# One scan of 1024 columns per state in place of four of 256, in the Mamba stage of a small vision tower

## The chip, the cores and the metric

One core of a Trainium2 chip. The metric is the device time of one execution in microseconds; three runs of the kernel before are shown by their median. Engines: PE is TensorE (matmuls and transposes, with weight loads, PEld, beside them), DVE is VectorE, ACT is ScalarE, POOL is GpSimd, SP is SyncE.

## The reference, cut to what matters

Eight sequences of 257 tokens of width 256 (a class token and 256 generated tokens) go through a Mamba block and then through a mixture of eight experts. The part that the change touches is the recurrence:

```python
dA = exp(dt[t, d] * A[d, n])                    # A = -exp(A_log), d < 512 channels, n < 16 states
dBx = dt[t, d] * B[t, n] * xc[t, d]
def step(h, inp):                                # over the tokens t, h starts at 0
    h = dA_t * h + dBx_t
    y_t = einsum('bdn,bn->bd', h, C_t)
```

The class token is the same for all eight sequences, so its state after one step (`h0`, 512 x 16) is computed once, and each sequence's recurrence over its 256 tokens starts from it.

## The kernel before

Three stages follow each other: "states" (the generated tokens' kernel and the class token), "mamba" (the stage of the change) and "experts".

In "mamba", time is laid out as 8 sequences (g) by NS = 16 states (n): 128 steps. Channels are KD = 4 blocks (k) of 128 partitions, tokens are GT = 256 columns, or CH = 2 blocks of 128. Each engine runs the same hand-written order, `steps` (L580): in step (g, n) it calls `scan` for state n of sequence g, then `finish` for a part of the output work of sequence g-1, then `project` for a part of the input work of sequence g+1. Which turn n holds which part is the table `TURNS` (L567). Sequences 1 to 6 run in a hardware loop, the first and the last beside it; before the first step, the whole of `project` runs once for sequence 0. Engines are tied only by semaphores; each waits in its own program order.

One state goes through these operations:
- POOL, `bx_of` (L694): bx = dtx transposed (tokens on partitions) times B, two instructions of 512 columns, two steps ahead, four buffers.
- PE, `to_channels` (L1027): eight 128x128 transposes of bx into a pair of PSUM banks (1024 columns, block k in columns 256k to 256k+255), two pairs in turn. It waits for the scan of two states earlier, half by half.
- ACT, `da_of` (L788): da = exp(neg_a * dt), four instructions of 256 columns, one step ahead, four buffers. Bank pair and da are signalled by half (two blocks k each).
- DVE, `scan_of` (L918): four `tensor_tensor_scan` of 256 columns, h = da * h + bx, each starting from the column h0[:, k, n], into hs (two buffers).
- PE, `to_time` (L1040): eight transposes of hs into banks 4 and 5, one bank for each token block c. Bank 4 must have been read by the accumulation of the state before.
- DVE, `add_of` (L931): yt[c] += bank * C, 512 columns. For c = 0 it is done for each state but the first, for c = 1 for the even ones; the odd ones of c = 1 go over ACT (`cy_of`, L799) and POOL (`yp_of`, L705).

DVE's step is scan n, add n-1, then finish and project. PE's step is to_time(n-1), to_channels(n+1), then finish and project: transposes of yt (turn 1), the output projection (4), and for the next sequence the transposes of xn (1), xin0, xin1, z0, z1 (2 to 5), xd (5), dtv0, dtv1 (6, 7), bc (9) and the transposes of dtx (12, 13). On DVE: yg (1, 2), xn (1), conv (3, 4), o and ln2 (5), stats3 (7), xt (8), fix (L976, turn 9), dt (L980, turn 10). On POOL: relv (L746) after fix in turn 9, dtx (L749) in turn 11. ACT moves dtx's transposes (dtxt0, dtxt1, L880) in turns 12 and 13; POOL's bx_of for the next sequence waits for them.

Of the kernel before, what the change touches and what calls it, by code (L numbers as in the profile page):

```python
# [19 lines left out]
ALU = mybir.AluOpType  # L20
# [3 lines left out]
P = 128  # L24
# [24 lines left out]
def vit_tower_kernel(nc, x, s4, cls, w_in, dpar, dtw_row, w_xp, w_out, ln_rows, w_g, c_fc, c_proj,  # L49
                     ident_in, tri_in, iota_in, tok_in, out):  # L50
    ctx = ExitStack()
    with ctx:
# [455 lines left out]
        with stage:  # L508
            def sa(name, shape, dt=F32):
# [25 lines left out]
            da = sa("da", [P, 4, KD, GT])  # L535
            hs = sa("hs", [P, 2, KD, GT])
# [19 lines left out]
             bt_ready, da_ready, scanned, ht_ready, y0_added, y1_added, cy_ready, yp_added, merged, tu_ready, tu_dve,  # L556
# [4 lines left out]
                "bt_ready da_ready scanned ht_ready y0_added y1_added cy_ready yp_added merged tu_ready tu_dve "  # L561
# [6 lines left out]
                pool=dict(rstdp=1, tap0=(3, 4), one_u=9, rel=9, dtx=11, merge=1, gate=3, rstd2=6, h1=6, rstd3=7),  # L568
                act=dict(xnt=1, xin=(2, 4), silu=(5, 5), xd=6, dtv=(7, 8), u=8, lnw=9, dtxt=(12, 13), xtt=9, logit=10),
# [107 lines left out]
            def _(pool):  # L677
                turn = TURNS["pool"]
                g_ = nc.gpsimd
                g_.memset(xin[:, :, 0:TAPS - 1], 0.0).then_inc(edge_ready, 1)  # L680

# [12 lines left out]
                def bx_of(g, s, n):  # L694

                    it = g * NS + n
                    wait(pool, bt_ready, 2 * (it - 3))
# [24 lines left out]
                def project(g, s, n):  # L722
# [24 lines left out]
                    if n == turn["dtx"]:  # L747
                        pool.wait_ge(dt_ready, g + 1)
                        g_.tensor_tensor(dtx[:, :, :], dt[:, s, :, :], xc[:, s, :, :], ALU.mult).then_inc(dtx_ready, 1)  # L749

# [33 lines left out]
            def _(act):  # L784
# [3 lines left out]
                def da_of(g, s, n):  # L788
                    it = g * NS + n
                    if n == 0:  # L790
                        act.wait_ge(dt_ready, g + 1)
                    for k in range(KD):
                        if k % 2 == 0:
                            wait(act, scanned, 2 * (it - 4) + k // 2 + 1)
                        ins = a(da[:, n % 4, k, :], dt[:, s, k, :], ACT.Exp, scale=neg_a[:, k, n:n + 1])  # L795
                        if k % 2:
                            ins.then_inc(da_ready, 1)
# [28 lines left out]
                def project(g, s, n):  # L826
# [44 lines left out]
                    if n == turn["lnw"]:  # L871
# [3 lines left out]
                        a(lw[:, :, :], ww[:, :, :], ACT.Ln).then_inc(lnw_ready, 1)  # L875
                    for c in range(2):
# [23 lines left out]
            def _(dve):  # L900
# [16 lines left out]

                def scan_of(g, s, n):  # L918
                    it = g * NS + n
                    wait(dve, ht_ready, 2 * (it - 1))  # L920
                    for k in range(KD):
                        if k % 2 == 0:
                            dve.wait_ge(bt_ready, 2 * it + k // 2 + 1)
                            dve.wait_ge(da_ready, 2 * it + k // 2 + 1)
                        ins = v.tensor_tensor_scan(hs[:, n % 2, k, :], da[:, n % 4, k, :],  # L925
                                                   bank[2 * (n % 2) + k // 2][:, (k % 2) * GT:(k % 2 + 1) * GT],
                                                   h0[:, k, n:n + 1], ALU.mult, ALU.add)
                        if k % 2:
                            ins.then_inc(scanned, 1)
# [13 lines left out]
                def scan(g, s, n, first, last):  # L943
                    scan_of(g, s, n)
                    if n >= 1:
# [70 lines left out]
                def flush(g, s, front):  # L1016
                    if not front:
# [5 lines left out]
            def _(pe):  # L1023
# [3 lines left out]
                def to_channels(g, s, n):  # L1027
                    it = g * NS + n
                    pe.wait_ge(bx_ready, CH * (it + 1))
                    for kk in range(2):  # L1030
                        b = bank[2 * (n % 2) + kk]
                        wait(pe, scanned, 2 * (it - 2) + kk + 1)
                        for i in range(2):
                            for c in range(CH):
                                k = 2 * kk + i
                                last = nc.tensor.transpose(b[:, i * GT + c * P:i * GT + (c + 1) * P],  # L1036
                                                           bx[:, n % 4, c, k * P:(k + 1) * P], ident[:, :])
# [632 lines left out]
```

## Time and profile before

| | |
|---|---|
| median of 3 runs | 1089.93 us (1089.67 to 1091.38) |
| the profiled execution's own time | 1092.51 us |
| its span, first to last instruction | 1090.7 us |
| mean granted TensorE clock | 0.871 |
| busy share of the span | PE 72%, PEld 65%, DVE 78%, ACT 45%, POOL 60% |

The profile is of one execution. Busy shares are over the whole span, though its stages have different limits; a stretch (a window of the span) tells more. A matmul's end is modelled. The granted clock is the share of full speed that TensorE was allowed: 1.0 is 2.4 GHz, 0.5 is 1.2 GHz. In the timeline a row gives start, duration, engine, line, operation, output<-input, and in brackets the engine's idle time before it with what ended it; xN merges N instructions of one kind, and the duration is then from the first's start to the last's end. In the groups of instructions a row gives line, engine, operation, output<-input with shapes, xcount, then busy time and mean nanoseconds of one, then the engine's idle time just before them and what ended it. Idle time of an engine that doesn't set the pace costs nothing.

### The profile page before, as it was taken

Reading aid. Unit: us, or ns where it says so; the run is one execution under the profiler, and the core shown is the slowest. Engines: PE = TensorE matmul, PEld = TensorE weight load, DVE = VectorE, ACT = ScalarE, POOL = GpSimd, SP = SyncE. Lnnn points to the kernel's source line nnn. Section 1 sums busy time; section 2 is a strip of 40 time slices with the busy share of each in tenths; the row PEclk is TensorE's granted clock in tenths of the full one; section 3 lists DMA queues with packets and bytes.
Section 4 is the critical chain, followed back from the end, with each engine's and each line's share of the span. In section 5 each row is a group of like instructions: output and inputs, shape, how many; then the busy total and the mean of one; then the engine's idle time right before and its main releaser. Section 6 shows DMA issues by size and latency. Waiting matters only on the chain. (4 is left out here: it accounts for less than half of the span.)

```text
span 1090.7 us, 18861 instructions
## 1 busy us (share of the span) xinstructions
PE 783.9 (72%) x5998; PEld 706.3 (65%) x5998; DVE 847.0 (78%) x1480; ACT 492.9 (45%) x1116; POOL 657.3 (60%) x710
## 2 busy tenths in 40 slices
PE   0554637778687697788787866663259999999997
PEld 0544426566676576667666755652149999999997
DVE  7995239999999999999999999892855565465652
ACT  2101247655656565566656666440014443244431
POOL 4862145665766848658657667643163767677673
PEclk9995669898898897987988989896559999999999
DMA  4001100000001001001010010000223332432310
GB/s 135 11 31 44 37 0 29 1 1 30 20 2 49 2 10 38 1 20 29 4 47 4 1 40 1 11 11 10 87 84 108 85 119 86 129 117 92 118 46 24
DMA packets 36563, 46.68 MB, mean 43 GB/s; under 512 B 14118, under 2 KB 27324, under 8 KB 36226
## 3 DMA queue, kind: packets, MB, share of 16 engines
q1 hardware_dynamic: 29570, 33.07, 9.4%
q0 software_dynamic: 6912, 12.66, 3.9%
q8 instruction: 36, 0.59, 0.2%
q14 instruction: 45, 0.37, 0.1%
HBM read 33.57 MB, written 11.81 MB: 42 GB/s over the span
## 5 line engine op out<-in xcount | busy, mean ns | idle before, releaser
L925 DVE TENSOR_TENSOR_SCAN hs<-da,h,bank 128x256 f32<-128x256 f32 x512 | 339.0, 721 | 10.9 <-PE bank L1036 8.9
L1052 PE MATMUL bank<-ident,hs 128*128 128x128 f32 x1024 | 164.5, 308 | 119.5 <-DVE yt L940 115.4
L1052 PEld LDWEIGHTS bank<-ident,hs 128*128 128x128 f32 x1024 | 131.0, 158 | 150.9 <-DVE hs L925 126.8
L795 ACT ACTIVATE da<-dt,neg_a 128x256 f32<-128x256 f32 x512 | 215.0, 504 | 1.1 <-issue 1.0
L702 POOL TENSOR_SCALAR bx<-dtxt,bc 128x512 f32<-128x512 f32 x256 | 186.1, 745 | 14.4 <-ACT dtxt L880 11.3
L1036 PE MATMUL bank<-ident,bx 128*128 128x128 f32 x1024 | 161.0, 310 | 5.6 <-POOL bx L702 5.6
L1588 PE MATMUL bank<-w2s,hts 128*112 128x256 f32 x1152 | 140.0, 281 | 12.0 <-DVE hts L1442 10.6
L1036 PEld LDWEIGHTS bank<-ident,bx 128*128 128x128 f32 x1024 | 142.2, 164 | 7.7 <-issue 4.2
L1588 PEld LDWEIGHTS bank<-w2s,hts 128*112 128x112 f32 x1152 | 135.4, 175 | 14.0 <-issue 14.0
L940 DVE SCALAR_TENSOR_TENSOR yt<-bank,bc,yt 128x512 f32<-128x512 f32 x176 | 123.4, 726 | 2.0 <-PE bank L1052 2.0
L1577 PE MATMUL bank<-xes,w1s 128*128 128x322 f32 (+1 forms) x768 | 118.0, 315 | 1.2 <-DVE xes L1421 1.2
L1577 PEld LDWEIGHTS bank<-xes,w1s 128*128 128x128 f32 x768 | 116.8, 193 | 1.5 <-issue 1.5
L814 ACT ACTIVATE cy<-bank,bc 128x512 f32<-128x512 f32 x56 | 38.5, 687 | 136.9 <-PE bank L1052 136.6
L1442 DVE TENSOR_TENSOR hts<-ht,hts 128x322 fp32r<-128x322 f32 (+1 forms) x128 | 75.5, 621 | 31.6 <-ACT ht L1292 31.1
L710 POOL TENSOR_TENSOR yp<-yp,cy 128x512 f32<-128x512 f32 x56 | 71.5, 1277 | 46.4 <-ACT cy L814 46.4
L1453 DVE SCALAR_TENSOR_TENSOR eo<-bank,wslot,acc 112x256 f32<-112x256 f32 x48 | 23.1, 482 | 93.5 <-PE bank L1588 90.1
L1519 POOL DMA_INDIRECT out<-eo,idx x48 | 50.8, 1057 | 66.0 <-DVE eo L1453 56.4
L1291 ACT ACTIVATE hts<-bank 128x322 fp32r<-128x322 f32 (+1 forms) x128 | 56.4, 440 | 62.1 <-PE bank L1577 47.5
L1506 POOL DMA_INDIRECT xr<-xt_scr,idx x48 | 50.8, 1057 | 34.2 <-issue 33.6
L1086 PE MATMUL bank<-xnt,win 128*128 128x256 f32 x256 | 67.1, 409 | 3.1 <-ACT xin L841 1.8
L1513 POOL DMA_INDIRECT acc<-out,idx x48 | 60.0, 1249 | 13.5 <-issue 13.5
L1279 ACT ACTIVATE xes<-bank 128x336 fp32r<-128x336 f32 x32 | 12.9, 450 | 120.6 <-PE bank L1563 120.4
(230 smaller groups left out, 1193.4 us busy)
## 6 DMA issues: line engine op xcount, KB each, us to landing
w<-in_c_fc SPq DMA_DIRECT2D x8, 1024.0 KB, 5.2
w<-in_c_proj SPq DMA_DIRECT2D x8, 1024.0 KB, 6.0
k_scr<-k_sb SPq DMA_DIRECT2D x8, 256.0 KB, 2.1
k_in<-k_scr SPq DMA_DIRECT2D x64, 32.0 KB, 2.2
x_res<-xn SPq DMA_DIRECT2D x8, 256.0 KB, 2.3
k_res<-k_in SPq DMA_DIRECT2D x8, 256.0 KB, 2.3
out<-h SPq DMA_DIRECT2D x8, 256.0 KB, 2.3
xt_scr<-xt SPq DMA_DIRECT2D x8, 256.0 KB, 2.3
```

Of the source, the lines that this page charges most:

```text
L702: g_.tensor_scalar(bx[:, n % 4, c, :], dtxt[:, s, c, :], bc[:, s, c, n + 1:n + 2], 1.0, ALU.mult, ALU.mult).then_inc(bx_ready, 1)
L710: g_.tensor_tensor(yp[:, s, :], yp[:, s, :], cy[:, i % 2, :], ALU.add).then_inc(yp_added, 1)
L795: ins = a(da[:, n % 4, k, :], dt[:, s, k, :], ACT.Exp, scale=neg_a[:, k, n:n + 1])
L925: ins = v.tensor_tensor_scan(hs[:, n % 2, k, :], da[:, n % 4, k, :], bank[2 * (n % 2) + k // 2][:, (k % 2) * GT:(k % 2 + 1) * GT], h0[:, k ...
L940: v.scalar_tensor_tensor(yt[:, s, c, :], bank[4 + c][:, :], scale, yt[:, s, c, :], ALU.mult, ALU.add)\
L1036: last = nc.tensor.transpose(b[:, i * GT + c * P:i * GT + (c + 1) * P], bx[:, n % 4, c, k * P:(k + 1) * P], ident[:, :])
L1052: last = nc.tensor.transpose(bank[4 + c][:, k * P:(k + 1) * P], hs[:, n % 2, k, c * P:(c + 1) * P], ident[:, :])
L1086: last = mm(P_BANK[:, i * GT:(i + 1) * GT], win[:, j, cols], xnt[:, j, :], start=(j == 0), stop=(j == KL - 1))
L1442: v.tensor_tensor(hts[:, 1, f, HALVES[h]], ht[:, i % 4, 0:n], hts[:, 0, f, HALVES[h]], ALU.subtract)\
L1513: g.indirect_dma_start(acc[:, m, :], None, out_rows, at(e, m), bounds_check=T - 1, oob_is_err=False).then_inc(acc_in, 16)
L1577: last = mm(bank[2 + i % 4][:, 0:n], w1s[:, w, j, f * P:(f + 1) * P], xes[:, x, j, HALVES[h]], start=(step == 0), stop=(step == len(produc ...
L1588: product = mm(bank[6 + m % 2][0:SLOT_P, 0:L], hts[:, x, f, m * SLOT_P:(m + 1) * SLOT_P], w2s[:, w, f, :], start=(step == 0), stop=(step = ...
```

## The change

The four scans of a state become one over all 1024 columns. A scan would carry the state from block k into block k+1, so column 0 of each block of da is zero (set once by a memset; ACT's exp now writes columns 1 to 255). What the first token needs of the class token's state, exp(neg_a * dt[0]) * h0, is added to the first input of each block in PSUM: a DVE instruction of four columns (`start_of`), issued directly after the scan of the state before. The products `edge` for the 16 states of a sequence are computed once a sequence: a product on POOL (turn 11), an exp on ACT (turn 12), a product on POOL (turn 13), 64 columns each. PE's step now has to_channels(n+1) ahead of to_time(n-1). Bank pairs, da and scans are signalled once a state instead of once a half, so all counts halve. In the long list of semaphores (left out) there are five new ones.

```diff
--- before.py
+++ after.py
@@ -533,6 +533,9 @@
             rstd = [sa(f"rstd{i}", [P, CH]) for i in range(2)]
             bx = sa("bx", [P, 4, CH, DI])
             da = sa("da", [P, 4, KD, GT])
+            e_in = sa("e_in", [P, KD, NS])
+            e_out = sa("e_out", [P, KD, NS])
+            edge = sa("edge", [P, 2, KD, NS])
             hs = sa("hs", [P, 2, KD, GT])
             yt = sa("yt", [P, 2, CH, DI])
             yp = sa("yp", [P, 2, DI])
@@ -553,20 +556,20 @@
 
...
             rstd_step = [rstdp_step, rstdt_step]
             DVE_P_STEPS, DVE_T_STEPS = 5, 2
 
             TURNS = dict(
-                pool=dict(rstdp=1, tap0=(3, 4), one_u=9, rel=9, dtx=11, merge=1, gate=3, rstd2=6, h1=6, rstd3=7),
-                act=dict(xnt=1, xin=(2, 4), silu=(5, 5), xd=6, dtv=(7, 8), u=8, lnw=9, dtxt=(12, 13), xtt=9, logit=10),
+                pool=dict(rstdp=1, tap0=(3, 4), one_u=9, rel=9, dtx=11, edge=13, merge=1, gate=3, rstd2=6, h1=6, rstd3=7),
+                act=dict(xnt=1, xin=(2, 4), silu=(5, 5), xd=6, dtv=(7, 8), u=8, lnw=9, edge=12, dtxt=(12, 13), xtt=9, logit=10),
                 dve=dict(stats1=0, xn=1, conv=(3, 4), fix=9, dt=10, yg=(1, 2), o=5, ln2=5, stats3=7, xt=8),
                 pe=dict(xnt=1, inproj=(2, 3, 4, 5), xd=5, dtv=(6, 7), bc=9, dtxt=(12, 13), ygt=(1, 1), out=4, xtt=9, logit=10))
             NY1, NYP = NS // 2, NS // 2 - 1
@@ -678,6 +681,7 @@
                 turn = TURNS["pool"]
                 g_ = nc.gpsimd
                 g_.memset(xin[:, :, 0:TAPS - 1], 0.0).then_inc(edge_ready, 1)
+                g_.memset(da[:, :, :, 0:1], 0.0).then_inc(da_edge, 1)
 
                 def chained(ins, count):
 
@@ -694,7 +698,7 @@
                 def bx_of(g, s, n):
 
                     it = g * NS + n
-                    wait(pool, bt_ready, 2 * (it - 3))
+                    wait(pool, bt_ready, it - 3)
                     if n == 0:
                         pool.wait_ge(pu_took, NPU * (g + 1))
                     apart(pool)
@@ -747,6 +751,11 @@
                     if n == turn["dtx"]:
                         pool.wait_ge(dt_ready, g + 1)
                         g_.tensor_tensor(dtx[:, :, :], dt[:, s, :, :], xc[:, s, :, :], ALU.mult).then_inc(dtx_ready, 1)
+                        g_.tensor_tensor(e_in[:, :, :], neg_a[:, :, :], dt[:, s, :, 0:1].broadcast_to([P, KD, NS]), ALU.mult).then_inc(e_prod, 1)
+                    if n == turn["edge"]:
+
+                        pool.wait_ge(e_exp, g + 1)
+                        g_.tensor_tensor(edge[:, s, :, :], e_out[:, :, :], h0[:, :, :], ALU.mult).then_inc(e_ready, 1)
 
                 def finish(g, s, n):
                     if n == turn["merge"]:
@@ -790,11 +799,10 @@
                     if n == 0:
                         act.wait_ge(dt_ready, g + 1)
                     for k in range(KD):
-                        if k % 2 == 0:
-                            wait(act, scanned, 2 * (it - 4) + k // 2 + 1)
-                        ins = a(da[:, n % 4, k, :], dt[:, s, k, :], ACT.Exp, scale=neg_a[:, k, n:n + 1])
-                        if k % 2:
-                            ins.then_inc(da_ready, 1)
+                        if k == 0:
+                            wait(act, scanned, it - 3)
+                        ins = a(da[:, n % 4, k, 1:GT], dt[:, s, k, 1:GT], ACT.Exp, scale=neg_a[:, k, n:n + 1])
+                    ins.then_inc(da_ready, 1)
 
                 def cy_of(g, s, n):
 
@@ -873,6 +881,9 @@
                         a(bc[:, s, :, :], P_BANK[:, 0:CH * XD].rearrange("p (c m) -> p c m", c=CH), ACT.Copy).then_inc(pu_took, 1)
                         act.wait_ge(one_u_ready, g + 1)
                         a(lw[:, :, :], ww[:, :, :], ACT.Ln).then_inc(lnw_ready, 1)
+                    if n == turn["edge"]:
+                        act.wait_ge(e_prod, g + 1)
+                        a(e_out[:, :, :], e_in[:, :, :], ACT.Exp).then_inc(e_exp, 1)
                     for c in range(2):
                         if n != turn["dtxt"][c]:
                             continue
@@ -915,18 +926,22 @@
                     return v.tensor_scalar(dst[:, c, :], src[:, c, :], mv[which][:, c, 0:1], rstd[which][:, c:c + 1],
                                            ALU.subtract, ALU.mult)
 
+                def start_of(g, s, n):
+
+                    it = g * NS + n
+                    if n == 0:
+                        dve.wait_ge(e_ready, g + 1)
+                    dve.wait_ge(bt_ready, it + 1)
+                    first = bank_pair[n % 2][:, :].rearrange("p (k t) -> p k t", k=KD)[:, :, 0]
+                    v.tensor_tensor(first, first, edge[:, s, :, n], ALU.add).then_inc(started, 1)
+
                 def scan_of(g, s, n):
                     it = g * NS + n
                     wait(dve, ht_ready, 2 * (it - 1))
-                    for k in range(KD):
-                        if k % 2 == 0:
-                            dve.wait_ge(bt_ready, 2 * it + k // 2 + 1)
-                            dve.wait_ge(da_ready, 2 * it + k // 2 + 1)
-                        ins = v.tensor_tensor_scan(hs[:, n % 2, k, :], da[:, n % 4, k, :],
-                                                   bank[2 * (n % 2) + k // 2][:, (k % 2) * GT:(k % 2 + 1) * GT],
-                                                   h0[:, k, n:n + 1], ALU.mult, ALU.add)
-                        if k % 2:
-                            ins.then_inc(scanned, 1)
+                    dve.wait_ge(da_ready, it + 1)
+                    dve.wait_ge(started, it + 1)
+                    v.tensor_tensor_scan(hs[:, n % 2, :, :].rearrange("p k t -> p (k t)"), da[:, n % 4, :, :].rearrange("p k t -> p (k t)"),
+                                         bank_pair[n % 2][:, :], 0.0, ALU.mult, ALU.add).then_inc(scanned, 1)
 
                 def add_of(g, s, n):
                     it = g * NS + n
@@ -942,6 +957,10 @@
 
                 def scan(g, s, n, first, last):
                     scan_of(g, s, n)
+                    if n < NS - 1:
+                        start_of(g, s, n + 1)
+                    elif not last:
+                        start_of(g + 1, 1 - s, 0)
                     if n >= 1:
                         add_of(g, s, n - 1)
                     elif not first:
@@ -1014,7 +1033,10 @@
                         dve.sem_inc(turn_ends, 1)
 
                 def flush(g, s, front):
-                    if not front:
+                    if front:
+                        dve.wait_ge(da_edge, 1)
+                        start_of(0, 0, 0)
+                    else:
                         add_of(g, s, NS - 1)
 
                 steps(dve, scan, project, finish, flush)
@@ -1027,19 +1049,16 @@
                 def to_channels(g, s, n):
                     it = g * NS + n
                     pe.wait_ge(bx_ready, CH * (it + 1))
-                    for kk in range(2):
-                        b = bank[2 * (n % 2) + kk]
-                        wait(pe, scanned, 2 * (it - 2) + kk + 1)
-                        for i in range(2):
-                            for c in range(CH):
-                                k = 2 * kk + i
-                                last = nc.tensor.transpose(b[:, i * GT + c * P:i * GT + (c + 1) * P],
-                                                           bx[:, n % 4, c, k * P:(k + 1) * P], ident[:, :])
-                        last.then_inc(bt_ready, 1)
+                    wait(pe, scanned, it - 1)
+                    for k in range(KD):
+                        for c in range(CH):
+                            last = nc.tensor.transpose(bank_pair[n % 2][:, k * GT + c * P:k * GT + (c + 1) * P],
+                                                       bx[:, n % 4, c, k * P:(k + 1) * P], ident[:, :])
+                    last.then_inc(bt_ready, 1)
 
                 def to_time(g, s, n):
                     it = g * NS + n
-                    pe.wait_ge(scanned, 2 * (it + 1))
+                    pe.wait_ge(scanned, it + 1)
                     for c in range(CH):
 
                         if c == 0:
@@ -1053,14 +1072,14 @@
                         last.then_inc(ht_ready, 1)
 
                 def scan(g, s, n, first, last):
+                    if n < NS - 1:
+                        to_channels(g, s, n + 1)
+                    elif not last:
+                        to_channels(g + 1, 1 - s, 0)
                     if n >= 1:
                         to_time(g, s, n - 1)
                     elif not first:
                         to_time(g - 1, 1 - s, NS - 1)
-                    if n < NS - 1:
-                        to_channels(g, s, n + 1)
-                    elif not last:
-                        to_channels(g + 1, 1 - s, 0)
 
                 def project(g, s, n):
                     def room(name):
```

## Rows read from the trace of the kernel before

**Rows 1.** The page: busy shares, and DVE in 40 slices of 27.3 us.

```profile
PE 783.9 (72%) x5998; PEld 706.3 (65%) x5998; DVE 847.0 (78%) x1480; ACT 492.9 (45%) x1116; POOL 657.3 (60%) x710
...
DVE  7995239999999999999999999892855565465652
```

**Rows 2.** Engines by stretch of 100 us, the first and last of five.

```profile
core 0: us, PE busy (x) PEld busy (x) DVE busy (x) ACT busy (x) POOL busy (x), PEclk, DMA share, GB/s
...
200.00:300.00 100.00, 74.97 (x473) 64.86 (x471) 98.13 (x162) 60.52 (x134) 70.41 (x79) 0.86 0.05 14
...
600.00:700.00 100.00, 72.24 (x474) 62.38 (x474) 95.40 (x165) 61.85 (x136) 65.03 (x74) 0.93 0.03 11
```

**Rows 3.** DVE's costliest groups of instructions from 200 to 700 us.

```profile
L925 DVE TENSOR_TENSOR_SCAN hs<-da,h,bank 128x256 f32<-128x256 f32 x434 | 287.5, 721 | 2.0 <-issue 1.0 <-PE bank L1052 1.0
...
L940 DVE SCALAR_TENSOR_TENSOR yt<-bank,bc,yt 128x512 f32<-128x512 f32 x149 | 104.5, 726 | 1.4 <-PE bank L1052 1.4
```

**Rows 4.** The scan's line over the span: durations, first and last start.

```profile
L925 DVE TENSOR_TENSOR_SCAN hs<-da,h,bank x512: 708/719/749, 157.4 to 734.4; 128x256 f32<-128x256 f32 x171
```

**Rows 5.** Timeline of DVE, 424 to 470 us.

```profile
441.46 2.65 DVE L925 TENSOR_TENSOR_SCAN hs<-da,h,bank 128x256 f32<-128x256 f32 x4
444.03 0.72 DVE L940 SCALAR_TENSOR_TENSOR yt<-bank,bc,yt 128x512 f32<-128x512 f32 x1
...
452.64 0.25 DVE L911 BATCH_NORM_AGGREGATE mv<-st 128x2 f32<-128x6 f32 x2 [0.15 <-DVE st L906]
...
457.25 2.65 DVE L925 TENSOR_TENSOR_SCAN hs<-da,h,bank 128x256 f32<-128x256 f32 x4
```

**Rows 6.** DVE's groups over the whole span, by shape: other sizes.

```profile
L980 DVE TENSOR_TENSOR dt<-lw,relv 128x1024 f32<-128x1024 f32 x8 | 9.7, 1210 | 2.5 <-POOL relv L746 2.5
...
L364 DVE TENSOR_TENSOR u<-bank,u_t 128x512 f32<-128x512 f32 x13 | 9.0, 691 | 0.5
...
L1347 DVE TENSOR_TENSOR_SCAN before<-within,entry 128x400 f32<-128x400 f32 x1 | 1.0, 991 | 0.0
...
L364 DVE TENSOR_TENSOR u<-bank,u_t 128x256 f32<-128x256 f32 x5 | 2.1, 424 | 0.2
...
L319 DVE TENSOR_TENSOR c_w<-c_w,c_lw 128x4 f32<-128x4 f32 x1 | 0.2, 161 | 0.0
```

**Rows 7.** Timeline of PE, 455 to 492 us.

```profile
457.65 1.60 PE L1052 MATMUL bank<-ident,hs 128*128 128x128 f32 x8
459.05 1.91 PE L1036 MATMUL bank<-ident,bx 128*128 128x128 f32 x8
...
462.80 1.04 PE L1052 MATMUL bank<-ident,hs 128*128 128x128 f32 x8
```

**Rows 8.** Timeline of PE, 502 to 524 us.

```profile
504.16 1.06 PE L1052 MATMUL bank<-ident,hs 128*128 128x128 f32 x8 [2.11 <-DVE yt L940]
505.84 1.96 PE L1036 MATMUL bank<-ident,bx 128*128 128x128 f32 x8 [0.61 <-POOL bx L702]
```

**Rows 9.** Stretches of one sequence; columns as in rows 2.

```profile
457.60:462.00 4.40, 4.40 (x23) 4.23 (x22) 4.40 (x9) 2.76 (x6) 0.60 (x1) 0.61 0.00 0
...
486.70:495.50 8.80, 8.79 (x35) 7.63 (x36) 8.65 (x17) 1.13 (x3) 6.92 (x10) 0.50 0.18 52
...
502.00:505.80 3.80, 1.11 (x9) 0.86 (x8) 3.80 (x7) 3.80 (x11) 3.80 (x4) 0.99 0.00 0
505.80:513.00 7.20, 6.46 (x31) 6.09 (x32) 7.20 (x13) 0.98 (x3) 7.20 (x8) 0.53 0.00 0
```

**Rows 10.** Timeline of all engines, 484 to 506 us: POOL.

```profile
500.89 2.35 POOL L746 TENSOR_TENSOR relv<-relv,absv 128x1024 f32<-128x1024 f32 x1 [2.18 <-DVE absv L976]
```

**Rows 11.** Timelines of POOL and of ACT, 430 to 460 us.

```profile
441.07 2.70 POOL L702 TENSOR_SCALAR bx<-dtxt,bc 128x512 f32<-128x512 f32 x4 [1.10 <-ACT dtxt L880]
...
438.08 0.60 ACT L880 ACTIVATE dtxt<-bank 128x512 f32<-128x512 f32 x1 [1.39 <-PE bank L1114]
```

**Rows 12.** Timeline of PE, 155 to 162 us.

```profile
156.25 3.68 PE L1036 MATMUL bank<-ident,bx 128*128 128x128 f32 x16 [2.26 <-POOL bx L702]
```

More of the change, by code:

```diff
@@ L555, in vit_tower_kernel @@
              conv_ready, xc_ready, absv_ready, u_ready, one_u_ready, lnw_ready, rel_fixed, dt_ready, dtx_ready, bx_ready,
-             bt_ready, da_ready, scanned, ht_ready, y0_added, y1_added, cy_ready, yp_added, merged, tu_ready, tu_dve,
+             bt_ready, da_ready, started, da_edge, e_prod, e_exp, e_ready, scanned, ht_ready, y0_added, y1_added, cy_ready, yp_added, merged, tu_ready, tu_dve,
              tu_act, gated, mvt_ready, rstdt_ready, ln2_ready, h1_ready, xt_ready, h1_stored, xt_stored, dve_p, dve_t,
@@ L560, in vit_tower_kernel @@
                 "conv_ready xc_ready absv_ready u_ready one_u_ready lnw_ready rel_fixed dt_ready dtx_ready bx_ready "
-                "bt_ready da_ready scanned ht_ready y0_added y1_added cy_ready yp_added merged tu_ready tu_dve "
+                "bt_ready da_ready started da_edge e_prod e_exp e_ready scanned ht_ready y0_added y1_added cy_ready yp_added merged tu_ready tu_dve "
                 "tu_act gated mvt_ready rstdt_ready ln2_ready h1_ready xt_ready h1_stored xt_stored dve_p dve_t "
```

## The prediction

> **What bounds the kernel now.** First the shares and the 40 slices [rows 1]: VectorE (DVE) has the largest busy share, and it is full from slice 7 to slice 27 only, which is the middle stage (its scans start from 157.4 to 734.4 us [rows 4]). The last stage belongs to TensorE and holds nothing that the change touches. The stretches of 100 us confirm it: of the five from 200 to 700 the first has DVE 98.1 us busy, PE 75.0, ACT 60.5, POOL 70.4, the last 95.4, 72.2, 61.9, 65.0, and the three between are like them [rows 2]. Next DVE's groups of instructions in 200 to 700, with the idle time ahead of them [rows 3]: the scan (L925) and the accumulation (L940) make up 392 of the 500 us and waited 3.4 us in all. So in this stage time is DVE's instruction time and nothing else; what the change is worth is the change of one DVE step, times 128 steps (8 sequences by 16 states), less what DVE newly waits for.
>
> **The scan.** The timeline gives start to start 2.65 us for the four 256-column scans of a state, though each is recorded as 721 ns: neighbours overlap by some 60 ns [rows 3 to 5]. 4 x 0.662 = 2.648 us. The new scan has 1024 columns in one instruction. No such scan is in the trace, so I split 721 ns into a fixed part and a part per column. Element-wise operations of 256, 512 and 1024 columns take 424, 691 and 1210 ns, that is 1.04 ns a column and about 157 fixed [rows 6]. The scan needs about twice that a column: 2.08 x 256 = 533, which leaves 188 fixed, near 157. Then the long one is 2.08 x 1024 + 188 = 2.32 us, and 2.26 after the same overlap. Ends: the only other scan, 400 columns from SBUF, takes 991 ns, a slope of 1.875, which gives 2.10 after overlap; 157 fixed gives 2.20 a column and 2.35. I take 2.26, as the fixed part is then nearest to the other operations' and the slope is twice theirs. Saving a step 0.39 us (0.30 to 0.55), x 128 = 49 us (38 to 70).
> The Trainium skill (DVE: opcode table, instruction layouts, handler registers and perf-mode slots, Datapath and trigger behaviour) says that the built-in scan sends its result back a stage and runs at half throughput. With the 0.96 GHz that it gives for VectorE that would be 2.08 ns a column, the middle value; the 400-column row would be below it only if its fixed part is smaller.
>
> **The added DVE instruction.** start_of adds four columns in PSUM before each scan, 128 times. No 4-column operation on PSUM is in the trace. A 4-column one in SBUF takes 161 ns on its own [rows 6]; two tiny ones in a row (L911) take 0.25 us together, so the second adds some 0.09 [rows 5]. I take 0.10 (0.06 to 0.16): 13 us (8 to 21). It waits for to_channels of the next state, and the scan waits for it, but it is issued a whole DVE step ahead, so its own latency is covered by the accumulation or, in turn 1, by yg and xn.
> Sum so far: -49 + 13 = -36 us.
>
> **Waits that appear.** The new order makes two deadlines earlier. start_of(n+1) sits directly behind scan n, ahead of add_of(n-1), so all eight transposes of to_channels(n+1) must be done by the end of scan n, not by the start of scan n+1. And PE now issues to_channels before to_time, so add_of(n-1) gets its data eight transposes later, and if to_channels has to wait for bx, to_time is held behind it. Eight transposes (the recorded time less some 0.17 for the last one's tail) take 0.87 to 0.90 us at full clock and 1.7 to 1.8 at the lower one [rows 7, 8]. In a plain turn that is harmless: PE starts at the end of scan n-1 (called S) and is done at S + 2.0, or S + 3.7 at the lower clock; DVE gets to add_of(n-1) at S + 0.1 + 0.65 + 2.26 + 0.1 = 3.1 at the earliest. The PE stall for "DVE yt L940" [rows 8] goes, since the first accumulation is over before PE comes to to_time; it was not on the path. Three places in a sequence are not plain, and the granted clock is low in each: 0.61 at 457.6, 0.50 at 486.7, 0.53 at 505.8, with 0.99 ahead of the last [rows 9]. I replay each with the rows' times.
> - Turns 2 and 3. PE is held until xn is written and issues its sixteen transposes from 457.65 on [rows 7]. to_channels(3) is there at 459.25, the first half of to_time(1) at 460.1. DVE's scan 2 starts at 457.25 [rows 5], ends now at 459.5, start at 459.6: add_of(1) waits 0.5. In the next turn xin0 ahead of them makes to_channels(4) 463.85 and to_time(2) 464.3: 0.3 more. Sum 0.8.
> - Turn 8. At 486.7 PE is at 0.50. dtv1 (2 us) stands ahead of to_channels(9); add_of(7) would wait 0.3.
> - Turns 10 and 11. POOL's relv (2.35 us) is released by DVE's fix [rows 10], then bx(12) follows; PE waits for it and issues to_channels at 505.84. Before, to_time(10) was done ahead of that, at 505.2 [rows 8]. Now it queues behind. DVE (fix over at 500.75): scan 10 to 503.0, start and add to 503.75, dt to 504.9, scan 11 to 507.15. At the lower clock to_channels(12) ends at 507.75 (0.6 late), to_time(10) half by half at 508.65 and 509.5 (0.8 and 0.2 late): 1.6 us. At full clock 0.1. PE was busy 1.11 us from 502.0 to 505.8 [rows 9] and now has nothing there, so I expect the lower clock: 1.5.
> Together 2.6 us for each of the 7 sequences that have both neighbours: +18 us (1 to 35: nothing but 0.1 in the third place; or double).
>
> **Other engines.** POOL gets e_in and edge (64 columns each). relv, 1024 columns, takes 2.35 us [rows 10]; 64 are 0.15 by proportion, and with a fixed part I give them 0.3 us each. They lie between dtx and bx of the next sequence, where POOL idles 1.1 us for dtxt [rows 11], so 0; uncovered they would be 0.6 x 8 = 5 us. ACT gets one exp of 64 columns, less than the 0.60 us of dtxt0's 512, right ahead of dtxt0, for which ACT idles 1.39 us [rows 11]: 0. The memset of column 0 is some 0.1 us, before the stage has its first dt. No DMA is added or moved; SP's queue is as before. The scanned, bt_ready and da_ready counts are halved, which makes ACT and PE wait for the whole state instead of half; da runs up to three states ahead, so 0. At the start PE's eight transposes at 156.25 were half covered by the first scan at 157.4 [rows 12, 4]: now all are waited for, +1 us, once.
>
> **Sum:** -49 + 13 + 18 + 1 = -17 us. Against the profiled execution (1092.51, of which 1090.7 is span) that is 1075; its median of three is 1089.93, so 1072.5.
>
> **Rivals.**
> 1. No wait appears: PE stays at full clock in the new order (it has no waits for L940, and its pauses get shorter). For: at full clock all three places come to almost nothing. Against: before the change the lower clock already stands at the same three places [rows 9]. -49 + 13 + 1: 1055.
> 2. Slower: head-of-line waiting on PE. to_time behind to_channels costs 1.6 us not in one step of a sequence but in all that fall into a stretch of lower clock. The three stretches last 4.4 + 8.8 + 7.2 = 20 us of 75 [rows 9], about five steps. From 3.2 such steps a sequence on (35 / 7 / 1.6) the change loses; with four: 4 x 1.6 x 7 = 45, less 35, +10: 1100. Against: in steps with no unit ahead of them even sixteen transposes at the lower clock come in time.
> 3. The long scan and the small add don't overlap with their neighbours as four equal scans do: 2.32 + 0.16 = 2.48 a step, a saving of 0.17, 21 us, eaten by the 18 + 1 of waits: 1087.5. The rows show overlap between unlike operations too (a scan at 441.46 runs 2.65, the add starts at 444.03 [rows 5]), which speaks against it. Of this kind is the rule of the Trainium skill (VectorE: DVE Perf Modes, The DRAIN you can't avoid) that the next operation doesn't start until the pipe is empty. Taken for the scans of before it would give 4 x 0.721 = 2.88 a step; the trace has 2.65, so it doesn't hold in full here.
> 4. The scan's time is all per column: 4 x 0.662 again. Then only costs are left, 13 + 1 and perhaps 9 of the waits: 1113. The element-wise operations have a fixed part [rows 6], so it is unlikely.
>
> **Chances.** Forecast 0.55 (own range 1060 to 1084, from the ends of the scan and the waits), rival 1 0.20, rival 2 0.13, rival 3 0.08, rival 4 0.04. The range leaves out rivals 2 and 4 and the lowest part of rival 1: 1048 to 1091. About 0.2% (2.2 us) is what a measurement of this kernel can tell. Faster: forecast, rival 1 and a third of rival 3, less the forecast's upper edge: 0.77. Same 0.06, slower 0.17.
>
> **What would show it.** L925 x128 with about 2.32 us each and start_of x128 near 0.16; DVE's stage of 577 us shorter by 17, but its idle in a sequence of about 75 us up by about 2.6 us, by waits for "PE bank" of both transposes at L940 and at the new add; PE's wait for "DVE yt L940" gone; PE waiting on POOL bx longer at turn 10; the granted clock still low three times a sequence. Wrong would be: a scan of 2.6 us (rival 4), no waits on PE (rival 1), waits in most turns (rival 2), start-to-start equal to duration (rival 3).

## The result and the profile after

The changed kernel takes 1084.61 us, the kernel before 1089.93 (medians of five runs each); the ratio is 0.9946, with an interval of 0.9933 to 0.9958. It is faster by 5.3 us, where 17 had been forecast. The profiled executions differ by 8.4 us (1092.51 and 1084.09): the one of before lies 2.6 above its median, the one of after 0.5 below. So 3 us of the difference between the two traces are spread between runs, and only 5.3 us are the change's.

The largest groups of the page of the changed kernel, as line, engine, operation, shapes, xcount, then busy time, mean ns, and idle time before them:

```profile
L943 DVE TENSOR_TENSOR_SCAN hs<-da,bank 128x1024 f32<-128x1024 f32 x128 | 291.5, 2277 | 2.7 <-PE bank L1071 2.6
L1055 PE MATMUL bank<-ident,bx 128*128 128x128 f32 x1024 | 163.9, 313 | 108.4 <-DVE hs L943 71.3
...
L1071 PE MATMUL bank<-ident,hs 128*128 128x128 f32 x1024 | 153.5, 300 | 4.1 <-DVE yt L955 4.1
...
L955 DVE SCALAR_TENSOR_TENSOR yt<-bank,bc,yt 128x512 f32<-128x512 f32 x176 | 127.0, 742 | 13.8 <-PE bank L1071 13.6
```

The added instruction, all its instances (min, median and max duration, first and last start):

```profile
L936 DVE TENSOR_TENSOR bank<-bank,edge x128: 145/152/171, 157.8 to 723.7; 128x4 f32<-128x4 f32 x128
its engine sat idle before it (us, times) until:
  PE bank L1055: 14.6, 13
```

The scan takes 2277 ns (forecast 2320), the small add 152, PE's wait for the accumulation (DVE's yt) is down from 115.4 us to 4.1 ([rows 8] shows one such wait before), and DVE now has the waits of the forecast: 13.6 us at L955 and 14.6 at L936, 9.8 of the latter once, for the first bank (before, the first scan waited 8.9 there). Turn 11 in the timeline of DVE, 429 to 436 us, and of all engines, 498 to 508 us:

```profile
429.61 2.27 DVE L943 TENSOR_TENSOR_SCAN hs<-da,bank 128x1024 f32<-128x1024 f32 x1
432.31 0.17 DVE L936 TENSOR_TENSOR bank<-bank,edge 128x4 f32<-128x4 f32 x1 [0.42 <-PE bank L1055]
433.16 0.75 DVE L955 SCALAR_TENSOR_TENSOR yt<-bank,bc,yt 128x512 f32<-128x512 f32 x1 [0.68 <-PE bank L1071]
434.10 0.75 DVE L955 SCALAR_TENSOR_TENSOR yt<-bank,bc,yt 128x512 f32<-128x512 f32 x1 [0.19 <-PE bank L1071]
434.77 2.28 DVE L943 TENSOR_TENSOR_SCAN hs<-da,bank 128x1024 f32<-128x1024 f32 x1
```

```profile
501.65 1.34 DVE L999 TENSOR_TENSOR dt<-lw,relv 128x1024 f32<-128x1024 f32 x1
502.92 2.27 DVE L943 TENSOR_TENSOR_SCAN hs<-da,bank 128x1024 f32<-128x1024 f32 x1
...
503.61 1.97 PE L1055 MATMUL bank<-ident,bx 128*128 128x128 f32 x8 [4.42 <-POOL bx L706]
...
505.37 1.92 PE L1071 MATMUL bank<-ident,hs 128*128 128x128 f32 x8
```

This is the forecast's third place: to_channels(12) waits 4.42 us for bx, to_time(10) behind it, both last 1.9 us, and DVE waits three times. The granted clock there (a stretch, columns as in [rows 2]) is the lower of its two levels:

```profile
503.60:507.00 3.40, 3.39 (x16) 3.39 (x17) 2.29 (x3) 0.00 (x0) 3.40 (x4) 0.50 0.00 0
```

What had not been forecast stands in conv, whose instructions are the same 96 (groups of DVE by shape; before, then after):

```profile
L967 DVE SCALAR_TENSOR_TENSOR cv<-xin,par,cv 128x256 f32<-128x256 f32 x96 | 55.4, 617 | 10.2 <-POOL cv L736 9.0
```

```profile
L986 DVE SCALAR_TENSOR_TENSOR cv<-xin,par,cv 128x256 f32<-128x256 f32 x96 | 60.0, 665 | 10.2 <-POOL cv L740 9.0
```

To find where the time went I split DVE's timeline from the start of its first scan to the start of what follows its last one: an instruction is charged from its own start to the next one's start, less the wait that is named there, and all sums are in us. Of conv's 96 instructions 84 lie in this stretch. The operations that are not listed take 49 to 50 us in every column. The later columns belong to experiments below.

| | before | after | e1 | e8 | e10 | e13 | e11 |
|---|---|---|---|---|---|---|---|
| whole stretch | 577.6 | 568.5 | 549.2 | 554.2 | 562.0 | 563.5 | 535.3 |
| scans | 329.1 | 282.2 | 281.9 | 281.5 | 281.6 | 329.2 | 281.4 |
| start_of | 0 | 10.0 | 0 | 8.9 | 9.5 | 0 | 8.0 |
| accumulation (yt) | 112.2 | 116.5 | 113.8 | 115.6 | 116.2 | 112.2 | 115.5 |
| conv | 49.9 | 54.6 | 53.6 | 53.9 | 54.1 | 36.7 | 36.8 |
| dt, xn, xt | 22.5 | 24.1 | 25.7 | 24.4 | 23.8 | 22.9 | 25.4 |
| named waits | 14.6 | 31.6 | 23.9 | 20.6 | 27.4 | 13.3 | 18.9 |

After less before: scans -46.9, start_of +10.0, the accumulation +4.3, waits +17.0, conv, dt, xn and xt +6.3; together -9.3, for a stretch that is 9.1 shorter.

### The profile page after: what moved, and what is told of

It is laid out like the page before. It is cut to its first block and busy times, and to the rows that moved or that the text cites. A ratio compares the mean times of both kernels' runs of the same rounds, so it can differ in the third digit from the quotient of the medians.

```text
span 1082.3 us, 18420 instructions
## 1 busy us (share of the span) xinstructions
PE 774.6 (72%) x5998; PEld 704.1 (65%) x5998; DVE 820.4 (76%) x1224; ACT 493.8 (46%) x1124; POOL 660.5 (61%) x727
## 5 line engine op out<-in xcount | busy, mean ns | idle before, releaser
L943 DVE TENSOR_TENSOR_SCAN hs<-da,bank 128x1024 f32<-128x1024 f32 x128 | 291.5, 2277 | 2.7 <-PE bank L1071 2.6
L1055 PE MATMUL bank<-ident,bx 128*128 128x128 f32 x1024 | 163.9, 313 | 108.4 <-DVE hs L943 71.3
L1055 PEld LDWEIGHTS bank<-ident,bx 128*128 128x128 f32 x1024 | 136.8, 162 | 131.5 <-POOL bx L706 58.1
L804 ACT ACTIVATE da<-dt,neg_a 128x255 f32<-128x255 f32 x512 | 214.6, 503 | 1.3 <-issue 1.3
L1071 PE MATMUL bank<-ident,hs 128*128 128x128 f32 x1024 | 153.5, 300 | 4.1 <-DVE yt L955 4.1
L1071 PEld LDWEIGHTS bank<-ident,hs 128*128 128x128 f32 x1024 | 136.7, 159 | 4.9 <-DVE hs L943 4.5
L955 DVE SCALAR_TENSOR_TENSOR yt<-bank,bc,yt 128x512 f32<-128x512 f32 x176 | 127.0, 742 | 13.8 <-PE bank L1071 13.6
L1461 DVE TENSOR_TENSOR hts<-ht,hts 128x322 fp32r<-128x322 f32 (+1 forms) x128 | 75.4, 619 | 32.0 <-ACT ht L1311 31.6
```

The lines of the kernel that those rows point to most:

```text
L804: ins = a(da[:, n % 4, k, 1:GT], dt[:, s, k, 1:GT], ACT.Exp, scale=neg_a[:, k, n:n + 1])
L943: v.tensor_tensor_scan(hs[:, n % 2, :, :].rearrange("p k t -> p (k t)"), da[:, n % 4, :, :].rearrange("p k t -> p (k t)"), bank_pair[n % 2 ...
L955: v.scalar_tensor_tensor(yt[:, s, c, :], bank[4 + c][:, :], scale, yt[:, s, c, :], ALU.mult, ALU.add)\
L1055: last = nc.tensor.transpose(bank_pair[n % 2][:, k * GT + c * P:k * GT + (c + 1) * P], bx[:, n % 4, c, k * P:(k + 1) * P], ident[:, :])
L1071: last = nc.tensor.transpose(bank[4 + c][:, k * P:(k + 1) * P], hs[:, n % 2, k, c * P:(c + 1) * P], ident[:, :])
L1461: v.tensor_tensor(hts[:, 1, f, HALVES[h]], ht[:, i % 4, 0:n], hts[:, 0, f, HALVES[h]], ALU.subtract)\
```

## The experiments

Each run is judged by its ratio to the kernel before on the same chip, as the chips differ by a few us; 0.001 is 1.09 us. Four hypotheses: W, the step is cheaper as forecast and waits on PE take the rest; L, POOL's late bx makes turn 11 wait; C, PE's low clock has a part in it; K, DVE instructions get slower while POOL works beside them.

**e1, the long scan alone.** It leaves out start_of, its products and with them the class token's state, and has PE's order of before. The line of the scan that changes:

```diff
-                    dve.wait_ge(started, it + 1)
+                    dve.wait_ge(bt_ready, it + 1)
```

> The changed kernel without start_of and without the products for it (the class token's state is left out of the recurrence), and with PE's order of before (to_time, then to_channels). Theory W (the step is cheaper as forecast, and the rest of the gain is lost to waits on PE and to DVE instructions that now coincide with POOL's): in the traces a state's scans cost DVE 2.57 us before and 2.20 after, so 0.37 x 128 = 47 us less, with some 3 to 10 us lost where instructions coincide differently: 1046 to 1053 us. Rival P (another engine sets the pace of a sequence as soon as DVE is 5 us faster): little better than the changed kernel, 1075 or more, with DVE's idle time up to 5 us a sequence.

1061.12 us, ratio 0.9725 (0.9701 to 0.9749), between what the two theories expected. The scans gave 47.2 us; conv, dt, xn and xt took back 6.9, waits 9.3 and the accumulation 1.6. No other engine set the pace: DVE's named waits are 24 of 549 us. W had underpriced what is lost when DVE alone gets faster (3 to 10 us).

**e2, PE's order of before.**

```diff
-                        to_channels(g, s, n + 1)
                         to_time(g, s, n - 1)
+                        to_channels(g, s, n + 1)
```

> The changed kernel with PE's order of before: to_time(n-1), then to_channels(n+1); start_of stays directly behind the scan. Theory W: the wait at the accumulation (about 1.9 us a sequence) goes, but to_channels comes later and is due at the end of scan n, so start_of waits instead, most where the granted clock is low: about as slow, 1080 to 1092. Rival H (the order alone is at fault): 1068 to 1073, all PE waits gone.

1104.95, ratio 1.0124 (1.0100 to 1.0149): slower than before, and by more than expected. Two rows (DVE's groups by shape): start_of waits 42 us (10 of them once, for the first bank), and xt, which happened to fall beside POOL's work, takes 15.6 us for 16 instructions, where before it took 8.5.

```profile
L936 DVE TENSOR_TENSOR bank<-bank,edge 128x4 f32<-128x4 f32 x128 | 20.2, 158 | 42.2 <-PE bank L1055 41.8
L926 DVE TENSOR_SCALAR xt<-h,mv,rstd 128x256 f32<-128x256 f32 x16 | 15.6, 1015 | 1.2 <-POOL rstd L696 1.2
```

So the new order of PE belongs to the change: with start_of right behind the scan, the order of before loses 19 us against the new one.

**e3, start_of behind the accumulation**, with PE's order of before:

```diff
                     scan_of(g, s, n)
+                    add_of(g, s, n - 1)
                     start_of(g, s, n + 1)
-                    add_of(g, s, n - 1)
```

> As e2, and start_of(n+1) behind add_of(n-1) in place of directly behind scan n, so that both deadlines are as before. Theory W: nearly no wait on PE is left (0.3 of 2.9 us a sequence), but where nothing lies between start_of and the scan that waits for it, the scan waits for its result, 0.1 to 0.15 us in some ten of 16 states: 1.2 us a sequence. Net 1.4 x 7 = 10 us less than the changed kernel: 1075. If the result's way costs more than 0.3 us a state, no gain: 1085 or more.

1085.07, ratio 0.9945 (0.9928 to 0.9961), no better than the changed kernel. Timeline of DVE, 440 to 450 us: where the scan stands right behind start_of, it starts 0.29 us after it, not 0.05.

```profile
439.92 0.16 DVE L936 TENSOR_TENSOR bank<-bank,edge 128x4 f32<-128x4 f32 x1
440.21 2.29 DVE L943 TENSOR_TENSOR_SCAN hs<-da,bank 128x1024 f32<-128x1024 f32 x1
```

start_of costs 21.9 us of DVE's timeline in place of 10.0, and 13.6 us of waits for to_channels stay, where W expected nearly none.

**e4, to_time ahead of to_channels in turn 11 alone** (`channels` holds the calls of to_channels):

```diff
+                    if n != 11:
                         channels()
                         to_time(g, s, n - 1)
+                    if n == 11:
+                        channels()
```

> The changed kernel with to_time(10) ahead of to_channels(12), in turn 11 alone, where to_channels waits for POOL's bx. Theory W: the wait of the accumulation there (0.68 + 0.19 us and about 0.2 lost overlap) goes, the 0.42 of start_of stays: 1.1 x 7 = 7 us less: 1077 to 1079. Rival C (the low granted clock is what costs, the order only says where it shows): the wait moves to the next turn, 1083 to 1086.

1075.13, ratio 0.9865 (0.9841 to 0.9889): 9 us less than the changed kernel, where W expects 7. Of turn 11's waits only the 0.42 us of start_of is left; rival C, that the wait only moves to the next turn, is out.

**e5 and e10, PE kept busy in its pause**: e5 issues the eight small products of turn 10 six times, e10 issues 24 transposes ahead of them. The edit of e10:

```diff
+                        for again in range(6):
+                            for c in range(CH):
+                                for j in range(KL):
+                                    nc.tensor.transpose(T_BANK..., xt[:, c, j * P:(j + 1) * P], ident[:, :])
```

> The changed kernel with the eight small products for the logits (turn 10 on PE) issued six times in place of once, same result, so that PE is busy for some 5 us of its pause before to_channels(12). Theory C (a good part of the wait in turn 11 is the low granted clock that follows the pause): the granted clock stays near 1.0 there, to_channels(12) and to_time(10) take 0.9 us each in place of 1.7, the waits of 0.42 + 0.68 + 0.19 us fall to 0.1 or less, 1.3 to 1.6 us a sequence: 1073 to 1076. Rival L (POOL's bx alone is late): waits as before, 1083 to 1087; over 1090 if the added products themselves delay to_channels(11) or (12).

> The changed kernel, with 24 transposes of xt into the idle bank ahead of the logit products of turn 10 (same result). The filler is real transposes, 2.6 us of the 4.4 us pause, and ends before bx(12) is there. Theory C (the low clock after the pause is part of the wait in turn 11): granted clock 1.0 at to_channels(12), the waits of 0.68 + 0.19 there become 0.1: 0.9 x 7 = 6 less, 1077 to 1080. Rival: the clock falls all the same, or is no matter, 1083 to 1087.

e5 settles nothing about C. 1106.57, ratio 1.0122 (1.0094 to 1.0149): the 48 products of eight columns lasted 6.29 us, longer than the pause, and so held up to_channels(12) themselves; and the granted clock fell to a mean of 0.64 in a stretch in which PE was busy throughout. PE's timeline and two stretches:

```profile
503.58 6.29 PE L1172 MATMUL bank<-wg,xtt 128*128 128x8 f32 x48
509.72 1.95 PE L1055 MATMUL bank<-ident,bx 128*128 128x128 f32 x8
```

```profile
503.00:507.00 4.00, 3.92 (x36) 3.69 (x34) 4.00 (x5) 3.75 (x9) 2.96 (x2) 1.00 0.00 0
507.00:511.00 4.00, 4.00 (x25) 4.00 (x26) 3.35 (x2) 1.00 (x4) 4.00 (x5) 0.64 0.00 0
```

e10 does: 1081.47, ratio 0.9890 (0.9869 to 0.9910), 6 us less than the changed kernel. In its timeline to_channels(12) comes as late as in the changed kernel, 0.69 us after the start of scan 11 in both (500.06 and 499.37 here, 503.61 and 502.92 there). But the clock is 1.00 in the stretch 500 to 504, to_channels(12) takes 1.09 us, and DVE has no wait in that turn; over the stage turn 11's waits are 1.4 us in place of 8.5.

```profile
499.37 2.27 DVE L943 TENSOR_TENSOR_SCAN hs<-da,bank 128x1024 f32<-128x1024 f32 x1
...
500.06 1.09 PE L1055 MATMUL bank<-ident,bx 128*128 128x128 f32 x8 [1.55 <-POOL bx L706]
500.99 1.04 PE L1071 MATMUL bank<-ident,hs 128*128 128x128 f32 x8
```

```profile
500.00:504.00 4.00, 3.71 (x32) 3.48 (x32) 4.00 (x5) 2.12 (x7) 4.00 (x5) 1.00 0.00 0
```

In the changed kernel the stretch 503.6 to 507 has a granted clock of 0.50. So C holds in this form: the wait of turn 11 needs the late bx and the low clock together, as the forecast's two sums for that place said (1.6 us at the lower clock, 0.1 at full), and by e4 two thirds of it need PE's new order too.

**e8 and e9, bx three states ahead**, in the changed kernel and in the one before (the main lines; the edits at the ends of a sequence are left out):

```diff
-                    if n < NS - 2:
-                        bx_of(g, s, n + 2)
+                    if n < NS - 3:
+                        bx_of(g, s, n + 3)
```

> The changed kernel with POOL's bx written three states ahead in place of two (four buffers are there), so that bx(12) is finished before relv. Theory L (POOL's lateness is what makes turn 11 wait): 0.42 + 0.68 + 0.19 us and the lost overlap go, as PE does to_channels(12) at the end of scan 10, at full clock: 1.3 to 1.6 us x 7: 1073 to 1076. Rival: relv is later by bx now, dt waits for it, or the bx that moves runs into conv: no gain, 1083 to 1088.

> The kernel before with POOL's bx three states ahead. Theory L (the gain of e8 is the return of a wait that the change made): before, PE did wait for bx there, but DVE did not, so nothing is to be had: 1088 to 1092. Rival: bx three ahead is worth the same in any version, 1077.

e8: 1071.62, ratio 0.9814 (0.9792 to 0.9837). e9: 1091.02, ratio 0.9985 (0.9968 to 1.0002). L holds: the edit gives 14 us where the change had made a wait (9 to 11 expected) and nothing clear where it had not. The named waits fall by 11 us (table), those of turn 11 to nothing.

**e6 and e7, POOL nearly free**: bx written in 8 of 512 columns, in the kernel before and in the changed one; the scan's input is left out for the other columns.

```diff
-                        g_.tensor_scalar(bx[:, n % 4, c, :], dtxt[:, s, c, :], ...
+                        g_.tensor_scalar(bx[:, n % 4, c, 0:8], dtxt[:, s, c, 0:8], ...
```

> The kernel before with POOL's bx written only in 8 of 512 columns (the rest is zero once, so the scan's input is left out for nearly all channels); POOL is nearly free. Theory K (some DVE instructions with two inputs in SBUF take longer while POOL writes bx): the conv instructions, 520 ns of DVE's time each on average, fall to 0.45 each, 49.9 to 43 us in all, dt, xn and xt fall too: 8 us less than the kernel before, 1080 to 1083. Rival N (no such coincidence, DVE's durations are its own): 1089 to 1091.

> The same edit in the changed kernel (same work left out). Theory K: conv falls from 54.6 us to the same 43 as in e6, dt, xn and xt by 3, and the wait for bx in turn 11 goes (1.3 us a sequence): 1084.6 - 11 - 3 - 10 = 1060, so 20 to 24 less than e6, against 5 between the unedited kernels. Rival N: only the wait goes, 1075, and 15 between the two.

e6: 1075.89, ratio 0.9852 (0.9829 to 0.9875). e7: 1053.72, ratio 0.9654 (0.9631 to 0.9678). K holds for the level: conv fell from 49.9 to 38.3 us in e6 (43 expected) and from 54.6 to 43.2 in e7, xn and xt from 14.6 to 9.3 in e6. It does not yet explain the difference: conv in e7 is still 4.9 us above e6, where the same 43 was expected for both, and POOL's accumulation, yp, was left at its full 512 columns. With bx nearly out of the way the change is worth 0.020 of 1090, that is 22 us, not 5; by the same split of DVE's timeline this comes mainly from the waits, which the change now raises by 8.8 us in place of 17.0.

**e11 and e13, conv kept clear**, in the changed kernel and in the one before, both with bx three ahead:

```diff
+                    if n in (4, 5) and not last:
+                        pool.wait_ge(conv_ready, 2 * (g + 1) + n - 3)
                     if n < NS - 3:
                         bx_of(g, s, n + 3)
```

> As e8 (bx three ahead), and POOL waits for the end of conv's first half ahead of bx in turn 4, and of the second half ahead of bx in turn 5, so that neither bx nor yp runs beside conv. Theory K: conv falls from 54 us to 43 to 45 in all, nothing waits for the bx that is later, as it is three ahead: 1071.6 - 9 = 1061 to 1063. Rival N: conv's time has another cause or the bx that is late is waited for: 1069 to 1075.

> The kernel before with the edit of e11 (bx three ahead, POOL's bx and yp held until conv is over). Theory K: conv falls from 49.9 us to e11's 37, 13 us less, and nothing else changes: 1075 to 1079, ratio 0.987 to 0.990. Then e11 and this differ by 25 to 29 us, which is what the change is worth with both obstacles away: -47 (scans) + 8 (start_of) + 3 (add) + 4 to 7 (waits on PE). Rival: before, conv is slow for another reason or the held bx is waited for, 1088 or more, and the difference is 38.

e11: 1050.50, ratio 0.9620 (0.9601 to 0.9640), 0.0194 (21 us) below e8, more than twice what was expected; 17 us of it are conv's. e13: 1081.23, ratio 0.9901 (0.9874 to 0.9927), at the edge of what was expected. conv's row in e11:

```profile
L991 DVE SCALAR_TENSOR_TENSOR cv<-xin,par,cv x96: 476/480/661, 122.9 to 589.1; 128x256 f32<-128x256 f32 x96
```

and in the changed kernel:

```profile
L986 DVE SCALAR_TENSOR_TENSOR cv<-xin,par,cv x96: 471/485/1492, 123.4 to 622.4; 128x256 f32<-128x256 f32 x96
```

The median was 485 ns before the edit too; the time was in the instructions that overlap POOL's bx or yp. Of the 84, in the changed kernel, 43 overlap nothing on POOL and last 480 ns on average, 31 overlap bx alone (834) and 9 bx and yp (1234). In the kernel before it is 44 (481), 29 (829) and 5 (999), the rest beside POOL's own part of conv. So the change moved conv against yp above all. In e11 and e13 all 84 are clear of POOL, conv costs 36.8 and 36.7 us, and its +4.7 is gone. One of the long places in the changed kernel, timelines of DVE and of POOL, 469 to 476 us (six conv instructions take 2.71 us in e11, 4.78 here):

```profile
467.30 2.28 DVE L943 TENSOR_TENSOR_SCAN hs<-da,bank 128x1024 f32<-128x1024 f32 x1
469.50 0.15 DVE L936 TENSOR_TENSOR bank<-bank,edge 128x4 f32<-128x4 f32 x1
469.55 0.74 DVE L955 SCALAR_TENSOR_TENSOR yt<-bank,bc,yt 128x512 f32<-128x512 f32 x1
470.21 4.78 DVE L986 SCALAR_TENSOR_TENSOR cv<-xin,par,cv 128x256 f32<-128x256 f32 x6
```

```profile
469.57 1.67 POOL L706 TENSOR_SCALAR bx<-dtxt,bc 128x512 f32<-128x512 f32 x2
471.21 1.43 POOL L714 TENSOR_TENSOR yp<-yp,cy 128x512 f32<-128x512 f32 x1
472.62 1.70 POOL L706 TENSOR_SCALAR bx<-dtxt,bc 128x512 f32<-128x512 f32 x2
```

With both obstacles away the change is worth 0.9901 - 0.9620 = 0.028, or 31 us (25 to 29 expected).

**e12, e8 without start_of** (the class token's state is left out), and **e14, e11 with xn and xt kept clear too:**

```diff
-                        start_of(g, s, n + 1)
```

```diff
+                    if n == 2 and not last:
+                        pool.wait_ge(xn_ready, CH * (g + 2))
+                    if n == 9 and not first:
+                        pool.wait_ge(xt_ready, CH * g)
```

> As e8 without start_of itself (the products for it stay; the class token's state is left out of the recurrence). Theory W: start_of costs DVE some 9 us in all and the waits that it takes are taken by the scan instead: 1061 to 1063. If start_of's early deadline costs by itself: 1056 or less.

> As e11, and POOL also waits for xn ahead of bx in turn 2 and for xt ahead of bx in turn 9. Theory K: xn falls from 8.4 to 4.5 us and xt from 8.1 to 4.8, as in e6: 7 us less than e11, ratio 0.955 to 0.957 in place of 0.962. Rival: POOL's ww and relv are later by the held bx and fix or dt wait for them: ratio 0.960 to 0.968.

e12: 1068.55, ratio 0.9777 (0.9754 to 0.9800), 4 us below e8, less than the 9 of start_of alone and than was expected: scans (+1.7 us), dt, xn and xt (+2.9) and the waits (+1.4) gave some back. The accumulation is 1.1 us below e8 and still 2.3 above the kernel before. e14: 1050.48, ratio 0.9608 (0.9588 to 0.9628), not told apart from e11; the rival of the expectation came. xn and xt fell by 7.5 us as theory K has it, but DVE now waits 2.6 us for POOL's ww, which the held bx delays, and its waits for PE rose by 2 us.

## Why the prediction was wrong

- **What bounds the kernel: right.** DVE sets the pace before and after.
- **The scan: nearly the right number, in part by luck.** Forecast -49 us, measured -46.9. The 2.65 us that the forecast takes from start to start for a state's four scans run from the first start to the last end; to the start of the next instruction it is 2.57 (441.46 to 444.03 in [rows 5]). That made the saving 10 us too large. The long scan takes 2.20 from start to start (467.30 to 469.50), where the forecast has 2.26, and that made it 7 us too small. The price itself was good: 2.32 us expected, 2.277 measured; with the 721 ns for 256 columns this gives 2.03 ns a column and 202 fixed, nearest to the middle one (2.08 and 188) of the three.
- **start_of: right.** Forecast 13 us, measured 10.0. The accumulation costs 4.3 more, which the forecast did not have; by e8 and e12 only 1.1 of such a rise hangs on start_of. A part of the rest is overlap lost at the waits: in the trace after, an accumulation with a wait behind it counts 0.75 us from its start, the others 0.66.
- **The waits: right in size and in their main place.** Forecast +18, measured +17.0. Turn 11 has 0.42 + 0.68 + 0.19 us, the forecast 0.6 + 0.8 + 0.2. Turn 2 has 0.46 (forecast 0.5) in one sequence and 0.3 + 0.68 in another; turn 8 has 0.5 (forecast 0.3) in five. Turn 7 adds 0.2 in five, which was not forecast. For turn 11 e10 and e8 show the cause to be as it was told.
- **The step that failed** is in the first part: that what the change is worth is the change of one DVE step less DVE's new waits. It takes for granted that DVE's other instructions keep their durations. conv, dt, xn and xt did not: +6.3 us, a term that the sum lacked. They depend on what POOL does at that moment, and the change moved the two against each other. For conv's +4.7 it is shown: with POOL kept away (e11 against e13) the difference is 0.1. dt's +1.0 is gone in e6 and e7 (7.9 us in both). For xn and xt (+0.7 together) only the dependence on POOL is shown (e6, e7, e14), not the difference. The rest of the gap between 17 and 5.3 us is 3 us of the two terms above with the accumulation, less 1 by the waits, and 3 us between profiled executions and medians, which no term can be given.
- The rivals: 1 (no wait) and 2 (waits in most turns) did not come. Rival 3 has no part: start_of costs 0.05 us start to start in a plain turn. Rival 4 is out with the scan's 2.277 us. The result lay inside the range; the size of the gain was three times too large.
- A sign stood in the trace of before: xn took 573 ns and o 410, the same operation with the same 256 columns, and conv 617 with 485 as its median.

```profile
L915 DVE TENSOR_SCALAR xn<-k_in,mv,rstd 128x256 f32<-128x256 f32 x16 | 8.5, 573 | 1.2 <-POOL rstd L692 1.2
...
L915 DVE TENSOR_SCALAR o<-o,mv,rstd 128x256 f32<-128x256 f32 x16 | 5.9, 410 | 9.7 <-POOL rstd L692 9.7
```

```profile
L967 DVE SCALAR_TENSOR_TENSOR cv<-xin,par,cv x96: 472/485/1051, 123.1 to 624.2; 128x256 f32<-128x256 f32 x96
```

- The Trainium skill (VectorE: DVE Perf Modes, Two Vector instructions with no wait between them) says that the second SBUF read interface, which a DVE instruction with two SBUF inputs or in a two-port mode uses, is shared with GpSimd. The runs agree: conv and dt (two inputs in SBUF) and xn and xt (one input, no PSUM) are the ones that lengthen, the scan (one input in PSUM) stays at 2256 to 2287 ns. The runs show that POOL's instructions are the cause; that it is by this interface, no run shows.

## What to carry to other kernels

When an engine that is 97% busy gets faster, its other instructions meet the neighbours at other moments: look in the trace for operations whose mean is well above their median, find what runs beside the long ones, and put the difference into the range, in both directions. Such changes are not worth a fixed sum: the long scan alone gave 5 us, POOL's work moved alone (bx three states ahead, and none beside conv) gave 11, and both together 41. Where two pieces of work for one engine wait for different partners, issue the one whose partner is punctual first in the turn where the other is late (e4; doing so in every turn, e2, cost 19 us), or make the late one earlier.

## What the runs showed of the hardware

- A conv instruction of 480 ns took 834 on average beside POOL's bx and 1234 (up to 1492) beside bx and yp; 84 of them took 37 us of DVE's timeline when kept clear and 48 to 55 when not (38 and 43 with the small bx).
- A scan right behind the small add that it waits for starts 0.29 us after it; with other work between, the add costs 0.05 us.
- In e5 PE ran 48 products of eight columns in a row for 6.29 us; its granted clock was 1.00 in the stretch 503 to 507 us and 0.64 from 507 to 511, though PE was busy throughout. In e10 it ran 24 transposes of 128 columns in that place, and the stretch behind them had 1.00.
